# Attention inside a fused network: the four engines' lists of one step laid in another order

## The chip, the cores and the metric

The kernel runs on one core of a Trainium2 chip, as one launch. The metric is the device time in microseconds, the median of three runs. All times here are microseconds unless a row says ns. Five instruction streams run beside each other and meet only at semaphores: PE (TensorE), ACT (ScalarE), DVE (VectorE), POOL (GpSimd) and SP (SyncE, which only issues transfers). Each works off its own list in the order written.

## The reference, cut to what matters

The program is one layer of a network on x of shape 2 x 1024 x 256: attention, a quantised matrix product, and two mixtures of experts with a small attention between them. The change touches the first attention alone:

```python
xn = layernorm(x, g_in)
q = (xn @ Wq).reshape(b, n, H, DH).transpose(0, 2, 1, 3) * scale   # 16 heads of 64
kv = xn @ Wkv                                # one head of keys and values for all 16
k, v = (kv[..., :DH], kv[..., DH:])          # a null key and a null value are put in front
sim = jnp.einsum('bhid,bjd->bhij', q, k) + bias      # bias: 16 x 1024 x 1024
sim = jnp.where(causal_mask, neg, sim)       # and a mask over the keys
attn = jax.nn.softmax(sim, axis=-1)
out = jnp.einsum('bhij,bjd->bhid', attn, v).transpose(0, 2, 1, 3).reshape(b, n, INNER) @ Wo
```

All is float32. The kernel keeps that precision by splitting operands into a high and a low part where it uses the faster float32 matmul (scores and values), and uses plain float32 matmuls for transposes, queries and the projection.

## The kernel before, in words

**Steps.** The attention is 64 steps, eight rounds of eight. A round takes one batch and a pair of query tiles of 128 rows, a long one (8, 7, 6 or 5 blocks of 128 keys, by causality) and a short one (1, 2, 3 or 4 blocks), so each step has nine blocks. A step of a round is a pair of heads. Rounds 0 and 1 (blocks 8 and 1) are called kind A here, 2 and 3 (7 and 2) kind B, 4 and 5 (6 and 3) kind C, 6 and 7 (5 and 4) kind D.

**The work of step g.** *Query*: PE multiplies weights and x (L2581), ACT copies the high part out (`q_hi`, L2418), DVE the low part (`q_lo`, L2500), SP moves them to their places. *Scores 0 to 5*: six chunks of up to 512 keys (L2569, L2570); 0 and 1 are the long row's first head, 2 and 3 its second, 4 and 5 the short row's two heads. DVE adds the bias to each chunk and keeps the minimum (L2491). *Exponentials*: four on ACT (L2428, each with a small readout of its sum), long row's two heads, then short row's two. DVE inverts the sums; POOL scales the long row (L2370), ACT the short one (`normalise_short`, L2440, two instructions). *Slots 0 to 4*: one or two key blocks each; PE transposes them (`turn`, L2598), ACT copies the high part (`high`, L2400), DVE makes the low part (`low`, L2509), PE multiplies by the values (`weigh`, L2621, L2622). *Outputs 0 and 1* (long and short row): ACT copies half of the result out (`o_low`, L2409), DVE adds (L2526), PE projects (`project`, L2634). At a round's end a null weight is transposed (L2607) and projected (L2639), and ACT copies the round's result out (L2446); the next round's first projection waits for that copy (`y_out`).

**What sets the order.** Each engine's list is written out by hand as the body of `for g in BODIES`, with work of steps g-2 to g+4 in body g; nothing reorders it. Scores and query share two PSUM banks in turn (`s_ps`). `RING` numbers their writes in PE's order, and the write with number e waits until number e-2 has been read by DVE (`wait(pe, s_read, e - 1)`). Transposed slots go through three banks (`t_ps`).

Of the kernel before, what the change touches and what calls it, by code (L numbers as in the profile page):

```python
# [9 lines left out]
ALU = mybir.AluOpType  # L10
# [2150 lines left out]
BODIES = range(-QLEAD, STEPS + 3)  # L2161
# [7 lines left out]
def exists(g):  # L2169
    return 0 <= g < STEPS  # L2170
# [4 lines left out]
for _g in BODIES:  # L2175
    if exists(_g + LEAD):
        for _i in range(5):
            RING["s", _g + LEAD, _i] = len(RING)
    if FIRST_Q <= _g + QLEAD < STEPS:
        RING["q", _g + QLEAD] = len(RING)  # L2180
    if exists(_g + LEAD):
        RING["s", _g + LEAD, 5] = len(RING)
# [79 lines left out]
def attention_stage(nc, sbuf, psum, sem, bias, keep):  # L2262
# [4 lines left out]
    with ExitStack() as st:  # L2267
# [49 lines left out]
        with nc.Block(no_gpsimd_drain=True) as block:  # L2317
# [27 lines left out]
            def _(pool):  # L2345
# [26 lines left out]
                def null_weights(g):  # L2372
# [5 lines left out]
                    for unit, row in enumerate(x.rows):  # L2378
                        pool.wait_ge(inv_ready, units_done(g, unit))
                        pool.tensor_tensor(null_w[x.round % 2][:, unit, 2 * x.pair:2 * x.pair + 2], null_column(x, row),  # L2380
                                           inv_sum[:, x.set, unit, :], ALU.mult).then_inc(null_w_ready, 1)

                for g in BODIES:
                    null_weights(g + 1)
                    diagonal(g + 4)
                    normalise_long(g + 2, 1)
                    put_null(g + 4)
                    normalise_long(g + 3, 0)

            @block.scalar  # L2390
            def _(act):
# [57 lines left out]
                for g in BODIES:  # L2449
                    normalise_short(g)  # L2450
                    if long_slots(g - 1) == 4:
                        outputs(g - 1, 0)
                    high(g, 1)
                    exps(g + 1, 1, 1)
                    high(g, 2)
                    outputs(g - 1, 1)
                    exps(g + 2, 0, 0)
                    high(g, 3)
                    if g > 1 and g % PAIRS == 1:
                        result(g // PAIRS - 1)  # L2460
                    exps(g + 2, 0, 1)
                    query(g + 4)
                    exps(g + 2, 1, 0)
                    high(g, 4)
                    if long_slots(g) == 3:
                        outputs(g, 0)
                    high(g + 1, 0)

            @block.vector
            def _(dve):  # L2470
# [66 lines left out]
                for g in BODIES:  # L2537
                    low(g - 1, 4)
                    scores(g + 2, 0)
                    low(g, 0)  # L2540
                    outputs(g - 1, 0)
                    scores(g + 2, 1)
                    scores(g + 2, 2)
                    low(g, 1)
                    scores(g + 2, 3)
                    low(g, 2)
# [9 lines left out]
            def _(pe):  # L2556
# [86 lines left out]
                for g in BODIES:  # L2643
                    scores(g + 2, 0)
                    if long_slots(g - 2) == 3:
                        project(g - 2, 0)
# [516 lines left out]
```

## Time and profile before

| | |
|---|---|
| median of three runs | 1028.41 (1027.01 to 1036.54) |
| the profiled execution: time, span | 1030.71, 1028.9 |
| PE busy over the span (matmuls) | 910.3 (88%) |
| DVE, ACT, POOL busy over the span | 796.2 (77%), 734.4 (71%), 606.3 (59%) |
| attention: first and last `o_ps` matmul | 63 to 590 |
| granted TensorE clock from 60 to 580 | 1.00 of full speed |

A timeline row shows the start, the busy time, engine, line, operation, output and inputs, shapes, the count of instructions merged in the row, and in brackets the idle time before it and what ended it. Instructions of one engine overlap at their ends, so the cost of one in a stream is the distance from its start to the next one's start, called its lapse here. A matmul of plain float32 leaves two records.

### The profile page before, as it was taken

To read this page: it belongs to the slowest core of one execution; us is meant where nothing else is said; L and a number is where in the kernel's file an instruction comes from. 1 tells how busy PE (TensorE), PEld (TensorE's weight loads), DVE (VectorE), ACT (ScalarE), POOL (GpSimd) and SP (SyncE) were. 2 spreads that over 40 slices of the span, in tenths; PEclk is the share of its full clock that TensorE was granted. 3 is DMA by queue.
4 is the path that set the end of the run, shared out by engine and by line. 5 is a ranking of instruction groups with operands and counts; after the bars stand their busy time and mean duration, and the time that the engine had idled before them with its cause. 6 is when DMAs were issued, how large, how long until landed. Compare 5 with 4: busy or idle time off the path is not lost. (4 is left out here: it accounts for less than half of the span.)

```text
span 1028.9 us, 22426 instructions
## 1 busy us (share of the span) xinstructions
PE 910.3 (88%) x6180; PEld 814.0 (79%) x6180; DVE 796.2 (77%) x2324; ACT 734.4 (71%) x1651; POOL 606.3 (59%) x699
## 2 busy tenths in 40 slices
PE   7889999999999999999999948969966752699997
PEld 5569989989899999999999836769955552599996
DVE  7579989989899999999998889747657787244443
ACT  2278889889899999999999847425654742566663
POOL 2288878878687666665665454660266278154444
PEclk8899999999999999999999978888978875799999
DMA  9266656666666666666666240357862624254453
GB/s 309 53 188 185 189 179 189 191 182 188 183 188 193 186 202 193 198 192 185 190 187 188 86 153 6 122 143 215 255 210 62 221 94 163 68 82 78 75 84 48
DMA packets 111427, 162.14 MB, mean 158 GB/s; under 512 B 16201, under 2 KB 85193, under 8 KB 110282
## 3 DMA queue, kind: packets, MB, share of 16 engines
q1 hardware_dynamic: 100200, 140.56, 46.4%
q0 software_dynamic: 10224, 18.00, 8.3%
q10 hardware_dynamic: 882, 2.14, 0.7%
q8 instruction: 54, 0.88, 0.4%
q14 instruction: 67, 0.55, 0.2%
HBM read 110.31 MB, written 25.17 MB: 132 GB/s over the span
## 5 line engine op out<-in xcount | busy, mean ns | idle before, releaser
L2370 POOL TENSOR_SCALAR probs<-probs,inv_sum 128x1024 f32<-128x1024 f32 (+3 forms) x128 | 303.0, 2367 | 115.8 <-DVE inv_sum L2535 115.8
L2509 DVE TENSOR_TENSOR pT_lo<-t_ps,pT_hi 128x512 fp32r<-128x512 f32 (+1 forms) x320 | 202.6, 634 | 4.6 <-ACT pT_hi L2400 2.3
L2428 ACT ACTIVATE probs<-probs,neg_max 128x1025 f32<-128x1025 f32 (+7 forms) x256 | 197.1, 770 | 8.2 <-DVE neg_max L2491 8.1
L2400 ACT ACTIVATE pT_hi<-t_ps 128x512 fp32r<-128x512 f32 (+1 forms) x320 | 176.5, 552 | 31.4 <-PE t_ps L2598 13.6
L2491 DVE CUSTOM_DVE_ANT_0 probs<-s_ps,bias_set,neg_null 128x512 f32<-128x512 f32 (+3 forms) x256 | 164.8, 644 | 21.9 <-PE s_ps L2570 15.3
L2598 PE MATMUL t_ps<-ident,probs 128*128 128x128 f32 x1152 | 168.0, 273 | 1.4 <-POOL probs L2370 0.7
L2621 PE MATMUL o_ps<-pT_hi,values 128*128 128x256 f32 x576 | 163.9, 304 | 0.3 <-DVE pT_lo L2509 0.3
L2569 PE MATMUL s_ps<-k_hi,q_hilo 128*128 128x512 f32 (+3 forms) x384 | 150.9, 397 | 3.9 <-PEq L2750 1.4
L2622 PE MATMUL o_ps<-pT_lo,values 128*128 128x256 f32 x576 | 150.9, 282 | 0.0
L2598 PEld LDWEIGHTS t_ps<-ident,probs 128*128 128x128 f32 x1152 | 134.5, 141 | 9.1 <-POOL probs L2370 1.4
L2570 PE MATMUL s_ps<-k_lo,q_one 128*128 128x512 f32 (+3 forms) x384 | 133.7, 348 | 0.0
L2621 PEld LDWEIGHTS o_ps<-pT_hi,values 128*128 128x128 f32 x576 | 108.7, 189 | 7.2 <-DVE pT_lo L2509 0.5
L2622 PEld LDWEIGHTS o_ps<-pT_lo,values 128*128 128x128 f32 x576 | 109.2, 190 | 6.3
L1989 POOL DMA_INDIRECT out_dram<-yacc,xs x39 | 63.8, 1637 | 84.7 <-DVE yacc L2058 51.4
L170 POOL DMA_INDIRECT routed_rows<-rt_rows,rt_rows_at x64 | 76.2, 1191 | 50.8 <-DVE rt_rows_at L217 28.5
L2569 PEld LDWEIGHTS s_ps<-k_hi,q_hilo 128*128 128x128 f32 x384 | 72.9, 190 | 15.0 <-issue 5.3
L2634 PE MATMUL y_ps<-wo,oT 128*128 128x256 f32 x256 | 77.1, 383 | 3.0 <-ACT yacc L2446 2.6
L2491 DVE CUSTOM_DVE_ANT_0 probs<-s_ps,bias_set,part_max 128x512 f32<-128x512 f32 (+3 forms) x128 | 70.3, 549 | 10.8 <-PE s_ps L2570 7.5
L2570 PEld LDWEIGHTS s_ps<-k_lo,q_one 128*128 128x128 f32 x384 | 73.2, 191 | 1.8
L2002 ACT ACTIVATE w_qkv<-m_x_ps,ln_b,ln_w 128x128 f32<-128x128 f32 x78 | 31.4, 454 | 59.5 <-PE m_x_ps L2072 59.5
L2526 DVE TENSOR_TENSOR oT<-o_ps,o_low 64x128 f32<-64x128 f32 x256 | 71.5, 279 | 2.4 <-ACT o_low L2409 0.6
L2581 PE MATMUL s_ps<-xs,wq_all 128*128 128x128 f32 x496 | 65.9, 276 | 1.2 <-DVE neg_max L2491 1.2
(385 smaller groups left out, 2108.0 us busy)
## 6 DMA issues: line engine op xcount, KB each, us to landing
bias_set<-bias_dram SPq DMA_DIRECT2D x16, 1024.0 KB, 5.4
bias_set<-bias_dram SPq DMA_DIRECT2D x16, 896.0 KB, 5.3
bias_set<-bias_dram SPq DMA_DIRECT2D x16, 768.0 KB, 4.9
bias_set<-bias_dram SPq DMA_DIRECT2D x16, 640.0 KB, 4.7
q_hilo<-q_hi SPq DMA_DIRECT2D x128, 64.0 KB, 2.1
q_hilo<-q_lo SPq DMA_DIRECT2D x128, 64.0 KB, 2.0
q_one<-q_hi SPq DMA_DIRECT2D x128, 64.0 KB, 2.1
bias_set<-bias_dram SPq DMA_DIRECT2D x16, 512.0 KB, 5.8
```

Of the source, the lines that this page charges most:

```text
L170: pool.indirect_dma_start(routed_rows, bass.IndirectOffsetOnAxis(ap=rt.all_rows_at[:, j, k:k + 1], axis=0), rt.all_rows[:, j, :], None).th ...
L2370: pool.tensor_scalar(keys, keys, inv_sum[:, x.set, 0, h:h + 1], None, ALU.mult).then_inc(normed, 1)
L2400: act.activation(pT_hi[n % 3][:, 0:count, :], t_ps[TURNS["slot", n] % 3][:, 0:2 * P * count], ACT.Copy).then_inc(hi_out, 1)
L2428: act.activation(p, p, ACT.Exp, scale=-1.0, bias=neg_max[:, x.set, row.unit, h:h + 1], accum_out=row_sum[:, x.set, row.unit, h:h + 1]).the ...
L2491: dve.tensor_tensor_reduce(probs_row(x, row, h)[:, 1 + P * first:1 + P * (first + count)], s_ps[e % 2][:, 0:P * count], bias_row(x, row, h ...
L2509: dve.tensor_tensor(pT_lo[n % 3][:, 0:count, :], t_ps[TURNS["slot", n] % 3][:, 0:2 * P * count].rearrange("p (n q) -> p n q", n=count), pT ...
L2569: pe.matmul(s_ps[e % 2][:, 0:P * count], q_hilo[x.set][h][:, mine], k_hi[:, cols], start=True, stop=False)
L2570: pe.matmul(s_ps[e % 2][:, 0:P * count], q_one[x.set][h][:, mine], k_lo[:, cols], start=False, stop=True).then_inc(s_ready, 1)
L2598: last = pe.transpose(t_ps[at % 3][:, P * (2 * m + h):P * (2 * m + h) + P], probs_row(x, row, h)[:, 1 + P * (k + m):1 + P * (k + m) + P], ...
L2621: pe.matmul(o_ps[row.unit], v, pT_hi[n % 3][:, m, :], start=(k + m == 0), stop=False)
L2622: last = pe.matmul(o_ps[row.unit], v, pT_lo[n % 3][:, m, :], start=False, stop=(k + m == row.blocks - 1))
L2634: pe.matmul(y_ps[:, row.unit, :], oT[row.unit][:], wo[:, x.pair, :], start=first, stop=False, skip_group_check=True).then_inc(projected, 1)
```

## The change

The four bodies and `RING` are written in a new order; no instruction is added or taken away inside a step, and all waits have the same conditions. On PE, body g now has two stretches of plain float32 work: turn 4, project of step g-1's long row, turn 0 of the next step and turn 1 in one, and project of step g-2's short row, turns 2 and 3 and the query in the other. Before there were four (kinds A and B) or five (C and D). The query stands before scores 4, where it stood between scores 4 and 5. Scores 0 of a step come a body earlier, at its end. ACT, DVE and POOL follow with new lists.

```diff
 for _g in BODIES:
...
+    if exists(_g + 2):
+        RING["s", _g + 2, 3] = len(RING)
+    if FIRST_Q <= _g + 4 < STEPS:
+        RING["q", _g + 4] = len(RING)
+    if exists(_g + 2):
+        RING["s", _g + 2, 4] = len(RING)
+    if exists(_g + 2):
+        RING["s", _g + 2, 5] = len(RING)
+    if exists(_g + 3):
+        RING["s", _g + 3, 0] = len(RING)
...
 (ACT)
                 for g in BODIES:
-                    normalise_short(g)
                     if long_slots(g - 1) == 4:
                         outputs(g - 1, 0)
-                    high(g, 1)
-                    exps(g + 1, 1, 1)
+                    exps(g + 2, 0, 0)
                     high(g, 2)
                     outputs(g - 1, 1)
-                    exps(g + 2, 0, 0)
+                    query(g + 4)
+                    exps(g + 2, 0, 1)
                     high(g, 3)
...
-                    exps(g + 2, 0, 1)
-                    query(g + 4)
+                    if long_slots(g) == 3:
+                        outputs(g, 0)
                     exps(g + 2, 1, 0)
                     high(g, 4)
-                    if long_slots(g) == 3:
-                        outputs(g, 0)
                     high(g + 1, 0)
+                    normalise_short(g + 1)
+                    high(g + 1, 1)
+                    exps(g + 2, 1, 1)
 (DVE)
                 for g in BODIES:
-                    low(g - 1, 4)
-                    scores(g + 2, 0)
                     low(g, 0)
+                    scores(g + 2, 2)
                     outputs(g - 1, 0)
-                    scores(g + 2, 1)
-                    scores(g + 2, 2)
+                    scores(g + 2, 3)
                     low(g, 1)
-                    scores(g + 2, 3)
                     low(g, 2)
+                    query(g + 4)
                     scores(g + 2, 4)
+                    invert(g + 1, 1)
+                    invert(g + 2, 0)
                     outputs(g - 1, 1)
                     low(g, 3)
-                    query(g + 4)
-                    invert(g + 1, 1)
-                    invert(g + 2, 0)
                     scores(g + 2, 5)
+                    scores(g + 3, 0)
+                    low(g, 4)
+                    scores(g + 3, 1)
 (PE)
                 for g in BODIES:
-                    scores(g + 2, 0)
-                    if long_slots(g - 2) == 3:
-                        project(g - 2, 0)
+                    turn(g, 1)
+                    scores(g + 2, 1)
                     weigh(g - 1, 3)
-                    turn(g, 1)
-                    turn(g, 2)
-                    scores(g + 2, 1)
                     scores(g + 2, 2)
                     weigh(g - 1, 4)
+                    scores(g + 2, 3)
+                    project(g - 2, 1)
+                    turn(g, 2)
                     turn(g, 3)
-                    project(g - 2, 1)
-                    scores(g + 2, 3)
+                    query(g + 4)
+                    scores(g + 2, 4)
                     weigh(g, 0)
-                    scores(g + 2, 4)
-                    if long_slots(g - 1) == 4:
-                        project(g - 1, 0)
-                    turn(g, 4)
-                    query(g + 4)
                     weigh(g, 1)
                     scores(g + 2, 5)
                     weigh(g, 2)
+                    scores(g + 3, 0)
+                    turn(g, 4)
+                    project(g - 1, 0)
                     turn(g + 1, 0)
```

On PE, in a step of kind B, from the query to the score chunk that takes its bank two writes later. Names: `wq_all` marks the query, `o_ps` a weigh, `t_ps` a turn. Before, that chunk is scores 0 of the next body (512 keys), the last row here:

```order
1156 L2581 MATMUL s_ps<-xs,wq_all 128x128 [waits s_read]
...
1158 L2621 MATMUL o_ps<-pT_hi,values 128x256 [waits t_read]
...
1162 L2569 MATMUL s_ps<-k_hi,q_hilo_1 128x256 [waits s_read]
...
1164 L2621 MATMUL o_ps<-pT_hi,values 128x256 [waits t_read]
...
1168 L2598 MATMUL t_ps<-ident,probs 128x128 [waits t_read,normed]
...
1170 L2569 MATMUL s_ps<-k_hi,q_hilo_0 128x512 [waits s_read,q_in0]
```

Now it is scores 5 of the same body, again the last row:

```order
1147 L2588 MATMUL s_ps<-xs,wq_all 128x128 [waits s_read]
...
1149 L2576 MATMUL s_ps<-k_hi,q_hilo_0 128x256 [waits s_read]
...
1151 L2628 MATMUL o_ps<-pT_hi,values 128x256 [waits t_read,oT_ready]
...
1155 L2628 MATMUL o_ps<-pT_hi,values 128x256 [waits t_read]
...
1159 L2576 MATMUL s_ps<-k_hi,q_hilo_1 128x256 [waits s_read]
```

Between the query and that chunk there were two weighs, a chunk and a turn; there are now a chunk and two weighs.

On ACT, the same kind of step, from the copies of slot 0 to the query's copy. Names: `pT_hi` is a high, `o_low` an output, `probs<-probs,inv_sum` the short row's scaling, `row_sum` an exponential. The change:

```order
441 L2407 ACTIVATE pT_hi<-t_ps 128x512 [waits turn_ready,pv_done] x2
442 L2447 ACTIVATE probs<-probs,inv_sum 128x256 [waits inv_ready]
...
444 L2407 ACTIVATE pT_hi<-t_ps 128x512 [waits turn_ready,pv_done]
445 L2435 ACTIVATE probs,row_sum<-probs,neg_max 128x257 [waits s_read,null_put]
446 L2416 ACTIVATE o_low<-o_ps 64x256 [waits pv_done,oT_ready]
447 L2435 ACTIVATE probs,row_sum<-probs,neg_max 128x769 [waits s_read,null_put]
448 L2407 ACTIVATE pT_hi<-t_ps 128x512 [waits turn_ready,pv_done]
449 L2416 ACTIVATE o_low<-o_ps 64x256 [waits pv_done,oT_ready]
450 L2425 ACTIVATE q_hi<-s_ps 128x256 [waits s_ready,q_in2]
```

The query's copy moved: before, both of the long row's exponentials and high 3 stood ahead of it in the body as well; now one exponential stands ahead of it and the other behind.

## Rows read from the trace of the kernel before

**Rows 1.** Windows: span, then busy of PE, PEld, DVE, ACT, POOL, clock, DMA, GB/s
```profile
300.00:320.00 20.00, 20.00 (x152) 18.93 (x151) 19.30 (x63) 18.70 (x46) 15.40 (x19) 1.00 0.71 198
```

**Rows 2.** Timeline, ACT's copy of the query, one in each body (columns as told above)
```profile
74.37 0.37 ACT L2418 ACTIVATE q_hi<-s_ps 128x256 fp32r<-128x256 f32 x1
...
143.87 0.38 ACT L2418 ACTIVATE q_hi<-s_ps 128x256 fp32r<-128x256 f32 x1 [0.84 <-PE s_ps L2581]
...
268.79 0.38 ACT L2418 ACTIVATE q_hi<-s_ps 128x256 fp32r<-128x256 f32 x1
279.10 0.38 ACT L2418 ACTIVATE q_hi<-s_ps 128x256 fp32r<-128x256 f32 x1 [1.16 <-PE s_ps L2581]
...
311.30 0.38 ACT L2418 ACTIVATE q_hi<-s_ps 128x256 fp32r<-128x256 f32 x1
...
544.34 0.39 ACT L2418 ACTIVATE q_hi<-s_ps 128x256 fp32r<-128x256 f32 x1
```

**Rows 3.** Timeline, PE and its weight loads (PEld) at the end of a round
```profile
273.80 1.12 PE L2639 MATMUL y_ps<-null_wo,null_wT 16*128 16x256 f32 x4
...
276.97 0.30 PEld L2634 LDWEIGHTS y_ps<-wo,oT 128*128 128x128 f32 x2 [0.99 <-ACT yacc L2446]
```

**Rows 4.** Timeline, DVE and PE, the first query of the loop
```profile
52.23 0.42 DVE L2500 SCALAR_TENSOR_TENSOR q_lo<-s_ps,q_hi 128x256 fp32r<-128x256 f32 x1 [1.46 <-ACT q_hi L2418]
...
52.81 0.47 PE L2569 MATMUL s_ps<-k_hi,q_hilo 128*128 128x512 f32 x1 [0.91 <-DVE q_lo L2500]
```

**Rows 5.** Timeline, ACT in a step of kind B
```profile
304.88 0.60 ACT L2400 ACTIVATE pT_hi<-t_ps 128x512 fp32r<-128x512 f32 x1 [0.28 <-PE t_ps L2598]
305.38 0.89 ACT L2440 ACTIVATE probs<-probs,inv_sum 128x256 f32<-128x256 f32 x2
...
307.20 0.50 ACT L2428 ACTIVATE probs<-probs,neg_max 128x257 f32<-128x257 f32 x1
...
307.71 0.60 ACT L2400 ACTIVATE pT_hi<-t_ps 128x512 fp32r<-128x512 f32 x1
308.33 0.38 ACT L2409 ACTIVATE o_low<-o_ps 64x256 f32<-64x256 f32 x1
308.61 1.03 ACT L2428 ACTIVATE probs<-probs,neg_max 128x897 f32<-128x897 f32 x1
...
309.76 0.38 ACT L2400 ACTIVATE pT_hi<-t_ps 128x256 fp32r<-128x256 f32 x1
```

**Rows 6.** Timeline, PE in the same steps
```profile
304.19 0.60 PE L2598 MATMUL t_ps<-ident,probs 128*128 128x128 f32 x4
304.54 0.48 PE L2569 MATMUL s_ps<-k_hi,q_hilo 128*128 128x512 f32 x1
...
305.10 0.28 PE L2621 MATMUL o_ps<-pT_hi,values 128*128 128x256 f32 x1
...
309.27 0.59 PE L2634 MATMUL y_ps<-wo,oT 128*128 128x256 f32 x2
309.70 0.60 PE L2598 MATMUL t_ps<-ident,probs 128*128 128x128 f32 x4
310.14 1.06 PE L2581 MATMUL s_ps<-xs,wq_all 128*128 128x128 f32 x8
...
311.51 0.28 PE L2569 MATMUL s_ps<-k_hi,q_hilo 128*128 128x256 f32 x1
...
311.75 0.28 PE L2621 MATMUL o_ps<-pT_hi,values 128*128 128x256 f32 x1
...
312.23 0.60 PE L2598 MATMUL t_ps<-ident,probs 128*128 128x128 f32 x4
```

**Rows 7.** Timeline, DVE in a step of kind A
```profile
165.07 0.74 DVE L2491 CUSTOM_DVE_ANT_0 probs<-s_ps,bias_set,neg_null 128x512 f32<-128x512 f32 x1
...
165.74 0.68 DVE L2509 TENSOR_TENSOR pT_lo<-t_ps,pT_hi 128x512 fp32r<-128x512 f32 x1
166.35 0.74 DVE L2491 CUSTOM_DVE_ANT_0 probs<-s_ps,bias_set,part_max 128x512 f32<-128x512 f32 x1
```

More of the change, by code:

```diff
@@ L2160 @@
 QLEAD = 4
-BODIES = range(-QLEAD, STEPS + 3)
+BODIES = range(-5, STEPS + 3)
 MOVES = 16 * 6
@@ L2175 @@
 for _g in BODIES:
[L2176 to L2182, printed above, removed]
+    if exists(_g + 2):
+        RING["s", _g + 2, 1] = len(RING)
+    if exists(_g + 2):
+        RING["s", _g + 2, 2] = len(RING)
+    if exists(_g + 2):
+        RING["s", _g + 2, 3] = len(RING)
+    if FIRST_Q <= _g + 4 < STEPS:
+        RING["q", _g + 4] = len(RING)
+    if exists(_g + 2):
+        RING["s", _g + 2, 4] = len(RING)
+    if exists(_g + 2):
+        RING["s", _g + 2, 5] = len(RING)
+    if exists(_g + 3):
+        RING["s", _g + 3, 0] = len(RING)
 def scores_done(g):
@@ L2370, in normalise_long, with null_weights @@
                     pool.tensor_scalar(keys, keys, inv_sum[:, x.set, 0, h:h + 1], None, ALU.mult).then_inc(normed, 1)
-                def null_weights(g):
+                def null_weights(g, unit):
                     if not exists(g):
@@ L2377, in null_weights @@
                         pool.wait_ge(null_turned, x.round - 1)
[L2378 to L2381, printed above, removed]
+                    pool.wait_ge(inv_ready, units_done(g, unit))
+                    pool.tensor_tensor(null_w[x.round % 2][:, unit, 2 * x.pair:2 * x.pair + 2], null_column(x, x.rows[unit]),
+                                       inv_sum[:, x.set, unit, :], ALU.mult).then_inc(null_w_ready, 1)
                 for g in BODIES:
[L2384 to L2388, printed above, removed]
+                    null_weights(g + 3, 0)
+                    diagonal(g + 5)
+                    normalise_long(g + 3, 1)
+                    put_null(g + 5)
+                    null_weights(g + 3, 1)
+                    normalise_long(g + 4, 0)
             @block.scalar
@@ L2449, in _ @@
                 for g in BODIES:
-                    normalise_short(g)
                     if long_slots(g - 1) == 4:
                         outputs(g - 1, 0)
-                    high(g, 1)
-                    exps(g + 1, 1, 1)
+                    exps(g + 2, 0, 0)
                     high(g, 2)
                     outputs(g - 1, 1)
-                    exps(g + 2, 0, 0)
+                    query(g + 4)
+                    exps(g + 2, 0, 1)
                     high(g, 3)
-                    if g > 1 and g % PAIRS == 1:
-                        result(g // PAIRS - 1)
-                    exps(g + 2, 0, 1)
-                    query(g + 4)
+                    if g >= PAIRS and g % PAIRS == 1:
+                        result((g - 2) // PAIRS)
+                    if long_slots(g) == 3:
+                        outputs(g, 0)
                     exps(g + 2, 1, 0)
                     high(g, 4)
-                    if long_slots(g) == 3:
-                        outputs(g, 0)
                     high(g + 1, 0)
+                    normalise_short(g + 1)
+                    high(g + 1, 1)
+                    exps(g + 2, 1, 1)
             @block.vector
```

## The prediction

> **What bounds the kernel now.** I read the windows first. In a window in the middle of the attention PE is busy all 20 us, at the full clock, DVE 19.30 and ACT 18.70, POOL 15.40 [rows 1]. So three engines are within 7% of each other: PE sets the pace, but an order that makes PE wait for ACT or DVE has almost nothing to absorb it. Then the timeline of one instruction that comes once in a body, ACT's copy of the query: four bodies of kind B take 311.30 - 279.10 = 32.20, so 8.05 each, and a body at a round's end takes 279.10 - 268.79 = 10.31 [rows 2]. The reader should see that 48 bodies (10 to 57) take 544.34 - 143.87 = 400.47 and the eight before them 69.50 [rows 2]. Last the waits inside a body, where the question is what each hand-over costs between the engines [rows 3 to 7].
>
> **What the change can give on PE.** A stretch of plain work seems to cost something at its end: the first chunk after a turn lasts 0.56 for two products of 512 keys [rows 6], where later ones need 0.47 (an estimate: twice 0.235, the share of 512 columns in the 0.24 that two products of 256 take [rows 6]). But the turn ahead of it has a lapse of 0.35, and the turn ahead of the query 0.44 [rows 6]: what the chunk loses, 0.09, the turn has won. Two or three stretches fewer are worth nothing to 0.05 a body, and I take nothing.
>
> **What it gives at a round's end.** Before, the first projection of a new round follows the last one of the old round by a chunk, a weigh and a chunk, and its weight load sits 0.99 waiting for ACT's copy of the result [rows 3]. Now turns, query, two chunks, three weighs and a turn lie between, over 4 us, and ACT has the copy in its list behind high 3, so that wait goes, at the three ends ahead of a round of kind A or B. Such a body is then its normal PE work, 8.05, and the null products, 1.12 [rows 3]: 9.2.
>
> **What it takes: the query's way back.** The query's bank is written again two writes later, and for that DVE must have read it (q_lo), for which ACT must have copied it. Before, that next write was scores 0 of the next body; now it is scores 5 of the same one. I follow the loop that this closes, through one body of kind B. From PE's turn 0 to ACT's high 0 is 304.88 - 304.19 = 0.69 [rows 5, 6]. ACT then works its new list in order: high 0 0.50, the short row's scaling 0.79 (0.89 less the 0.10 by which the next one overlaps), high 1 0.50, the second short exponential 0.51 and 0.10 more because an output begins only after the end of what stands ahead of it (a high ahead of one has 0.62 in place of 0.50), output 0 0.28, the first long exponential 1.15, high 2 0.62, output 1 0.38 [rows 5]. That is 5.52 until the query's copy begins. The copy takes 0.38 [rows 2], q_lo begins 0.03 later and takes 0.42, and PE begins 0.16 after its end (52.81 - 52.65) [rows 4]: 0.99. From there PE does scores 5 0.24, weigh 2 0.48, the next scores 0 0.47, turn 4 0.44, a projection 0.43 [rows 6]: 2.06, and reaches the next turn 0. The loop is 5.52 + 0.99 + 2.06 = 8.57, against 8.05 now, and no part of it lies beside another. Nothing else in a body is later than this: scores 5 holds everything behind it on PE, and all others wait for PE.
>
> The other kinds differ by their sizes. An exponential costs (1.03 - 0.50) / 5 = 0.106 for each 128 keys [rows 5], the scaling twice that. Kind C: scaling +0.21, short exponential +0.11 - 0.10, long exponential -0.11, no output 0 there -0.28, on PE scores 5 +0.12 and turn 4 of one block -0.22: 8.30. Kind D: +0.42, +0.11, -0.21, -0.28, high 2 of one block -0.22, on PE nearly nothing: 8.39. In kind A the ACT loop is short (8.1) and another is longer: PE's scores 1 to DVE, and there scores 1, low 0, scores 2, output 0, scores 3, low 1, low 2, q_lo. With 0.67 for a chunk of 512 and 0.61 for a low or an output [rows 7] that is 3 x 0.67 + 4 x 0.61 + 0.42 + 0.16 = 5.03; on PE from scores 5 to turn 0 1.84 (turn 4 of one block, 0.22), turns 0 and 1 0.79, scores 1 0.56 and its tail 0.34 (a turn's 0.69 less its 0.35 [rows 5, 6]): 8.56.
>
> **The sum.** Bodies 10 to 57 hold 6 of kind A, 16 of B, 16 of C and 10 of D: 51.4 + 137.1 + 132.8 + 83.9 = 405.2. Six of them carry null products; there PE comes to scores 5 late by 1.1 and the stall is hidden, so they are 9.2, 4.7 more in all; six null turns of two transposes are 6 x 0.22 = 1.3. Together 411.2 against 400.47: **+10.7**. The eight bodies before become 8 x 8.56 + 0.22 + 0.64 = 69.3 against 69.50. The start and the end of the loop have few queries and I count them as even. The profiled execution took 1030.71, so 1041; it stands 2.3 above the median of the runs, and on their scale the sum is 1028.4 + 10.5 = 1039.
>
> Terms that no row shows: whether ACT's losses around an output stay where it stands between other neighbours. Without all of them (0.10, 0.12 and 0.12 a body) kind B is 8.23, C and D lose 0.24, and the sum falls to about +1; with 0.07 more for scores 5's own first product and 0.10 more in the hand-overs, over 46 bodies, it rises to +18. I take the rows as they stand, since an output has such neighbours in both lists. POOL's and SP's lists cost nothing: POOL has 4.6 of 20 us free [rows 1], the long row's two scalings begin after the inversions and end over 1 us ahead of the turn that needs them, and a query's transfers have some 9 us until scores 0 as before; if that cover went, PE would stand at turn 0 or scores 0 instead.
>
> The Trainium skill, "TensorE: Matmul & The Clock Gate" (Part 2, step 1), says that TensorE pulls a weight load ahead of matmuls in flight. By it the load for scores 5 would be done while the weigh runs, and about 0.1 of the 0.16 behind q_lo would go: 0.1 x 46 = 4.6 less, +6. The trace disagrees where a wait is involved: the weight load itself was the one that waited, 0.99 [rows 3].
>
> **The rivals.**
> (1) The query's way back is hidden, and only the ends of rounds are left: faster. It needs ACT to reach the query's copy when PE is done with the query, which means that ACT is not bound to turn 0. PE's own time from the query's start to scores 5 is 0.81 (its 1.06 less the overlap) + 0.24 + 2 x 0.48 = 2.0 [rows 6]; the bare chain is 1.06 until the query's end, 0.10 until ACT can copy, and 0.99, so 2.15 [rows 2, 4, 6]. So even an ACT that stands ready leaves 0.1 in kinds A and B, and from there it decides by ACT's delay. For it: ACT has 1.3 of 20 us free [rows 1]. Against it: eight ACT instructions stand between high 0 and the copy. Gain 10.31 - 9.2 = 1.1 at three ends of rounds, and 0 to 2.8 of the bare 0.1 back in 28 bodies: 1025 to 1028.
> (2) The weight load is ahead, all else as forecast: 1034.
> (3) The loops are longer: DVE's scores 0 now wait for turn 4, with low 4 and scores 1 behind them. In kind B that loop is 0.6 us shorter than the one above; with hand-overs 0.1 longer at six places it draws level and disturbs it. Price about 0.2 a body: +9 more, 1047.
> (4) The fewer stretches are worth what the 0.09 of a first chunk looks like, and nothing waits: 2.5 x 0.09 x 64 = 14 less, and 4 for the ends, 1010. The turns' lapses speak against it.
>
> **Chances and range.** Forecast (loops as the rows give them, 1031 to 1045) 0.64; rival 1 0.17; rival 2 0.06; rival 3 0.10; rival 4 0.03. One per cent, about what a measurement of this kernel can tell from no change, is 10.3, so the forecast sits on that bound: slower takes over half of its 0.64, 0.35, and all of rival 3, 0.45; faster by more has rival 4 and a little for what none of these holds, 0.05; within 1% the rest, 0.50. The range takes in most of rival 1 and the forecast's upper end: 1024 to 1046; the likeliest case alone 1031 to 1045.
>
> **What would show it.** In the trace after, the weight load or matmul of scores 5 (L2576, 256 keys in kind B) should wait for DVE's q_lo (L2507) in nearly every body of 2 to 57, 0.3 to 0.5 each; ACT's copies of the query should be 8.5 apart in A and B, 8.3 to 8.4 in C and D; the wait for `yacc` should be gone, and PE's busy share of the attention fall below 97%. If q_lo is always read before PE gets to scores 5, the forecast is wrong and rival 1 or 4 stands; if the copies are 8.8 apart with the wait at scores 0 or turn 0, rival 3.

## The result, and the profile after

The changed kernel takes **1041.06** (17 runs, 1038.27 to 1047.94) against 1029.66 of the kernel before (17 runs, 1025.03 to 1036.54): a ratio of 1.0116, 95% interval 1.0097 to 1.0136. The forecast was 1039 in 1024 to 1046, with 0.50 for within 1% and 0.45 for slower; it came out slower by 1.2%, with an interval that begins just under 1%. The profiled execution of the change took 1041.19, its span 1039.4.

The window in the middle of the attention, as [rows 1] shows it for before (span, then busy of PE, PEld, DVE, ACT, POOL, clock, DMA, GB/s):

```profile
300.00:320.00 20.00, 19.76 (x142) 17.89 (x141) 18.51 (x56) 16.87 (x42) 14.53 (x20) 1.00 0.60 173
```

PE looks as busy as before, 19.76 of 20, but its rows in 20 us fell from 152 to 142, and ACT and DVE lost 1.8 and 0.8 of busy time. Short waits between matmuls hardly show in PE's busy time, because the profile models the ends of matmuls; the count shows them. From 80 to 580 PE is busy 493.76 of 500 (99%; 495.26 before), so the sign "below 97%" was not seen. So the lapses come next, the same copies of the query as in [rows 2]:

```profile
71.21 0.39 ACT L2425 ACTIVATE q_hi<-s_ps 128x256 fp32r<-128x256 f32 x1
...
141.37 0.39 ACT L2425 ACTIVATE q_hi<-s_ps 128x256 fp32r<-128x256 f32 x1 [0.33 <-PE s_ps L2588]
...
271.55 0.39 ACT L2425 ACTIVATE q_hi<-s_ps 128x256 fp32r<-128x256 f32 x1
280.91 0.39 ACT L2425 ACTIVATE q_hi<-s_ps 128x256 fp32r<-128x256 f32 x1
...
315.27 0.39 ACT L2425 ACTIVATE q_hi<-s_ps 128x256 fp32r<-128x256 f32 x1
...
554.09 0.38 ACT L2425 ACTIVATE q_hi<-s_ps 128x256 fp32r<-128x256 f32 x1 [0.54 <-PE s_ps L2588]
```

Bodies 10 to 57 take 554.09 - 141.37 = 412.72 against 400.47, four bodies of kind B (315.27 - 280.91) / 4 = 8.59 each against 8.05, the body with null products before them 9.36 against 10.31. The whole difference of the two spans, by stretches:

| stretch | before | change | difference | forecast |
|---|---|---|---|---|
| start to the first copy of a query in the loop | 51.82 | 50.09 | -1.7 | 0 |
| from there to body 2 | 22.55 | 21.12 | -1.4 | 0 |
| bodies 2 to 9 | 69.50 | 70.16 | +0.7 | -0.2 |
| bodies 10 to 57 | 400.47 | 412.72 | +12.2 | +10.7 |
| from there to the last copy of a result | 48.58 | 51.01 | +2.4 | 0 |
| the rest of the program | 435.98 | 434.30 | -1.7 | 0 |
| sum | 1028.9 | 1039.4 | +10.5 | +10.5 |

In bodies 2 to 57, where the granted clock is 1.00 in both profiles, the change takes 482.88 against 469.97: 12.9 more. The rest of the sum lies outside them.

What PE's weight loads waited for between 80 and 580, the wait of [rows 3] among it (us in all, times, the longest). Before:

```profile
PEld y_ps L2634 <- ACT yacc L2446: 3.2, 3, 1.2
PEld t_ps L2607 <- issue: 3.0, 6, 0.6
```

In the change:

```profile
PEld s_ps L2576 <- DVE q_lo L2507: 6.7, 27, 0.3
PEld t_ps L2605 <- DVE pT_lo L2516: 6.1, 7, 1.2
...
PEld y_ps L2641 <- ACT yacc L2453: 0.3, 1, 0.3
```

The first line of the change is the query's way back: the waits are 0.24 to 0.33 long in kind B and 0.16 to 0.19 in A, and none is listed in plain bodies of C and D. The third is the wait of a round's first projection, 3.2 in three places before and nearly gone. The second, at turn 1 behind a null turn, was not in the forecast; before, the null turn itself (L2607) had waits, 3.0 in six places. A body of kind B, ACT first (answering to [rows 5]), then PE and DVE where the loop closes ([rows 4, 6]):

```profile
301.82 0.60 ACT L2407 ACTIVATE pT_hi<-t_ps 128x512 fp32r<-128x512 f32 x1 [0.27 <-PE t_ps L2605]
...
304.50 1.03 ACT L2435 ACTIVATE probs<-probs,neg_max 128x897 f32<-128x897 f32 x1
...
305.65 0.60 ACT L2407 ACTIVATE pT_hi<-t_ps 128x512 fp32r<-128x512 f32 x1
306.27 0.38 ACT L2416 ACTIVATE o_low<-o_ps 64x256 f32<-64x256 f32 x1
306.67 0.39 ACT L2425 ACTIVATE q_hi<-s_ps 128x256 fp32r<-128x256 f32 x1
```

```profile
301.13 1.04 PE L2605 MATMUL t_ps<-ident,probs 128*128 128x128 f32 x8
...
305.86 1.28 DVE L2516 TENSOR_TENSOR pT_lo<-t_ps,pT_hi 128x512 fp32r<-128x512 f32 x2
307.09 0.42 DVE L2507 SCALAR_TENSOR_TENSOR q_lo<-s_ps,q_hi 128x256 fp32r<-128x256 f32 x1
...
307.57 0.19 PEld L2576 LDWEIGHTS s_ps<-k_hi,q_hilo 128*128 128x128 f32 x1 [0.33 <-DVE q_lo L2507]
...
309.72 0.71 PE L2605 MATMUL t_ps<-ident,probs 128*128 128x128 f32 x5
```

From turn 0 to ACT's copy 306.67 - 301.13 = 5.54 (forecast 5.52), from there to scores 5 0.90 (0.99), from scores 5 to the next turn 0 2.15 (2.06): 8.59. The loop is there with all three parts. In C its parts are 5.22, 0.89 and 2.05, in D 5.23, 0.91 and 2.15. There too scores 5 begins only 0.06 to 0.08 after q_lo's end, so it is the same wait, too short to be listed. In A the forecast's other loop, over DVE's list, is there: from turn 0 to DVE's scores 1 1.70 (1.69 forecast), from there to scores 5 4.90 (5.03), from scores 5 to turn 0 1.90 (1.84). In B, DVE is hardly ahead of it: q_lo starts as low 2 ends, 0.42 after the copy.

### The profile page after: what moved, and what is told of

Same layout as the page of the kernel before. It is cut to its first block and busy times, and to the rows that moved or that the text cites. A ratio compares the mean times of both kernels' runs of the same rounds, so it can differ in the third digit from the quotient of the medians.

```text
span 1039.4 us, 22432 instructions
## 1 busy us (share of the span) xinstructions
PE 916.7 (88%) x6180; PEld 810.7 (78%) x6180; DVE 806.3 (78%) x2324; ACT 735.1 (71%) x1651; POOL 607.7 (58%) x699
## 5 line engine op out<-in xcount | busy, mean ns | idle before, releaser
L2516 DVE TENSOR_TENSOR pT_lo<-t_ps,pT_hi 128x512 fp32r<-128x512 f32 (+1 forms) x320 | 199.8, 634 | 10.2 <-ACT pT_hi L2407 7.6
L2498 DVE CUSTOM_DVE_ANT_0 probs<-s_ps,bias_set,neg_null 128x512 f32<-128x512 f32 (+3 forms) x256 | 161.7, 645 | 2.0 <-PE s_ps L2577 1.3
L2605 PE MATMUL t_ps<-ident,probs 128*128 128x128 f32 x1152 | 159.1, 273 | 4.4 <-DVE pT_lo L2516 4.4
L2605 PEld LDWEIGHTS t_ps<-ident,probs 128*128 128x128 f32 x1152 | 136.8, 141 | 29.4 <-DVE pT_lo L2516 6.1
L2576 PE MATMUL s_ps<-k_hi,q_hilo 128*128 128x512 f32 (+3 forms) x384 | 148.3, 386 | 6.7 <-DVE q_lo L2507 1.5
L2628 PE MATMUL o_ps<-pT_hi,values 128*128 128x256 f32 x576 | 151.9, 288 | 1.0 <-DVE pT_lo L2516 0.9
L2629 PE MATMUL o_ps<-pT_lo,values 128*128 128x256 f32 x576 | 148.0, 281 | 0.0
L2368 POOL COPY probs<-neg_null 128x2 f32<-128x2 f32 x128 | 19.5, 187 | 168.2 <-PE t_ps L2605 155.2
```

Source lines behind the costliest of these rows:

```text
L2498: dve.tensor_tensor_reduce(probs_row(x, row, h)[:, 1 + P * first:1 + P * (first + count)], s_ps[e % 2][:, 0:P * count], bias_row(x, row, h ...
L2516: dve.tensor_tensor(pT_lo[n % 3][:, 0:count, :], t_ps[TURNS["slot", n] % 3][:, 0:2 * P * count].rearrange("p (n q) -> p n q", n=count), pT ...
L2576: pe.matmul(s_ps[e % 2][:, 0:P * count], q_hilo[x.set][h][:, mine], k_hi[:, cols], start=True, stop=False)
L2605: last = pe.transpose(t_ps[at % 3][:, P * (2 * m + h):P * (2 * m + h) + P], probs_row(x, row, h)[:, 1 + P * (k + m):1 + P * (k + m) + P], ...
L2628: pe.matmul(o_ps[row.unit], v, pT_hi[n % 3][:, m, :], start=(k + m == 0), stop=False)
L2629: last = pe.matmul(o_ps[row.unit], v, pT_lo[n % 3][:, m, :], start=False, stop=(k + m == row.blocks - 1))
```

## The experiments

All ratios are to the kernel before, run on the same chip beside them. Lapses of a plain body, read as above from the profile of each (A to D are the kinds); a single run has no ratio:

| kernel | A | B | C | D | median | ratio |
|---|---|---|---|---|---|---|
| before | 8.18 | 8.05 | 8.04 | 8.17 | 1029.66 | 1 |
| forecast of the change | 8.56 | 8.57 | 8.30 | 8.39 | 1039 | |
| the change | 8.51 | 8.59 | 8.16 | 8.28 | 1041.06 | 1.0116 |
| scores 5 behind weigh 2 | 8.27 | 8.35 | 7.98 | 8.28 | 1032.91 | 1.0033 |
| and scores 4 a weigh later | 8.25 | 8.35 | 7.98 | 8.34 | 1032.04 | 1.0034 |
| before, query alone moved | 9.09 | 8.72 | 9.02 | 9.15 | 1078.19 (one run) | |
| copy done twice | 8.67 | 8.87 | 8.43 | 8.56 | 1061.56 (one run) | |
| before, a stretch less | 8.17 | 8.05 | 8.03 | 8.18 | 1029.51 | 1.0001 |
| second projection as before | 8.50 | 8.58 | 8.15 | 8.28 | 1039.31 | 1.0083 |

**1. Scores 5 behind weigh 2** (on the change, PE alone).

```diff
-                    scores(g + 2, 5)
                     weigh(g, 2)
+                    scores(g + 2, 5)
                     scores(g + 3, 0)
```

> The changed kernel with one pair of steps exchanged on PE: weigh 2 ahead of scores 5, so that the query's bank is asked for 0.48 us later in a body; every other list is as in the change. Theory (the loss is the query's way back, which holds PE at scores 5): PE's part of that loop falls from 2.06 to 1.58, so kind B goes from 8.59 towards 8.1, until the next loop binds (low 2 to weigh 2, and scores 3 to scores 4), some 8.25 to 8.3; kind A 8.51 to 8.2, C 8.16 to 8.0 to 8.05, D 8.28 to 8.17. Over the bodies 2 to 57 that is 12 to 13 less: 1028. Rival (PE is simply slower in the new order, through the places of the pieces): the copies of the query stay 8.5 to 8.6 apart in A and B, 1041.

1032.91, ratio 1.0033 (1.0015 to 1.0051): 8 of the 11 us are back by the exchange of two steps on one engine; bodies 2 to 57 take 475.02, so 7.9 of their 12.9 are back. A, B and C fell as expected. D did not, and two rows of it show why:

```profile
502.04 0.43 DVE L2507 SCALAR_TENSOR_TENSOR q_lo<-s_ps,q_hi 128x256 fp32r<-128x256 f32 x1 [0.39 <-ACT q_hi L2425]
502.38 0.74 DVE L2498 CUSTOM_DVE_ANT_0 probs<-s_ps,bias_set,neg_null 128x512 f32<-128x512 f32 x1
```

In D, DVE itself waits 0.39 for ACT's copy, and its scores 4 stands behind q_lo. PE's scores 0 takes the bank of scores 4, and waits 0.29 for it: the same way back, over the next bank.

**2. Scores 4 one weigh later as well.**

```diff
-                    scores(g + 2, 4)
                     weigh(g, 0)
+                    scores(g + 2, 4)
                     weigh(g, 1)
```

> The changed kernel with scores 5 behind weigh 2, as in the exchange that gave 1033, and scores 4 also one weigh later on PE: weigh 0, scores 4, weigh 1, weigh 2, scores 5, scores 0 of the next list. In that exchange a body of kind B took 8.35, of which scores 4 stood 0.16 on PE behind DVE's scores 3, and A, C, D took 8.27, 7.98, 8.28. Theory (what is left over 8.05 in kind B is that wait and nothing on PE itself): weigh 0's 0.24 covers it, B 8.13 to 8.2, the others as they were, 1030. Rival (in kind B ACT's list binds as well, since its turn 0 follows at once): B stays 8.3 to 8.35, 1033.

1032.04, ratio 1.0034 (1.0013 to 1.0054), B 8.35 still: a miss. The rival has the number but not the reason. PE's weight loads show no wait in this body any more, and yet it goes at DVE's pace:

```profile
290.23 1.28 DVE L2516 TENSOR_TENSOR pT_lo<-t_ps,pT_hi 128x512 fp32r<-128x512 f32 x2
291.46 0.43 DVE L2507 SCALAR_TENSOR_TENSOR q_lo<-s_ps,q_hi 128x256 fp32r<-128x256 f32 x1
291.81 0.47 DVE L2498 CUSTOM_DVE_ANT_0 probs<-s_ps,bias_set,neg_null 128x256 f32<-128x256 f32 x1
```

```profile
290.97 0.38 PE L2628 MATMUL o_ps<-pT_hi,values 128*128 128x256 f32 x1
...
291.57 0.39 PE L2628 MATMUL o_ps<-pT_hi,values 128*128 128x256 f32 x1
...
292.44 0.47 PE L2576 MATMUL s_ps<-k_hi,q_hilo 128*128 128x512 f32 x1
```

Weigh 1 starts at 290.97 and weigh 2 at 291.57, each 0.05 to 0.06 after the end of a low (290.23 + 0.69 = 290.92 and 290.23 + 1.28 = 291.51; one low lasts 0.69), and scores 0 starts 0.16 after DVE's scores 4. The first product of the two weighs lasts 0.38 instead of 0.28, which may be why the view lists no wait. By these rows DVE's list from scores 1 to scores 4 is the next bound in B, as in A; no run tested that alone.

**3. The query alone moved** (on the kernel before; PE and DVE, ACT's list as it was).

```diff
                     weigh(g, 0)
+                    query(g + 4)
                     scores(g + 2, 4)
...
                     turn(g, 4)
-                    query(g + 4)
...
```

> The kernel before with the query alone moved on PE and on DVE to the place ahead of scores 4, so that scores 5 of the same body take its bank; ACT's list is as before, with the copy of the query behind high 3 and both long exponentials. Theory (the copy's place in ACT's list and the bank's next writer make a loop): from turn 0 to the copy ACT needs 311.30 - 304.19 = 7.11, the way back 0.99, then scores 5 0.24 and weigh 2 0.48: 8.82 in kind B against 8.05, and as much in the others; some 0.75 x 50 bodies more, 1055 to 1080, with PE's wait at scores 5. Rival (the moved query costs nothing by itself, the loss of the change is its other parts'): 1030.

1078.19, B 8.72, the others 9.0 to 9.15, with PE's weight load waiting 0.34 to 0.39 for q_lo in the bodies of kind B. The move alone costs 48 us (one run). In the change ACT's copy stands 5.54 behind turn 0 in place of 7.11, but 2.15 of PE's work follow in the loop where 0.72 were summed here, so B is only 0.13 shorter in the change. A, C and D are 0.6 to 0.9 shorter there; no run shows which of the new lists does that.

**4. The copy done twice** (on the change).

```diff
+                    act.activation(tiles.q_spare[g % 2][:], s_ps[e % 2][:, 0:2 * P], ACT.Copy, scale=DH ** -0.5)
                     act.activation(q_hi[g % 2][:], s_ps[e % 2][:, 0:2 * P], ACT.Copy, ...
```

> The changed kernel with ACT copying the query twice, the first time into a spare place that nobody reads: 0.28 to 0.38 more on ACT ahead of the copy that counts, nothing on the other engines. Theory (kind B is held by the loop over ACT's list, kind A by one over DVE's, with 8.1 of 8.5 on ACT): B 8.59 + 0.28 to 0.38 = 8.87 to 8.97, A 8.51 to 8.55; C and D, whose loops go over ACT too, +0.25 to 0.38. In all 42 bodies of B, C and D of the 48 in the middle, 11 to 16 more: 1052 to 1057. Rival (all kinds wait on DVE, and ACT has room): 1041 to 1043.

B, C and D grew by 0.28, 0.27 and 0.28, one copy's lapse: they are held over ACT's list. A grew by 0.16, more than expected: by that its ACT loop is only 0.12 shorter than its DVE loop, not 0.4 (8.1 for 8.5). Bodies 10 to 57 take 425.05, 12.3 more, within what was expected; the single run's 1061.56 is over it, with a lower mean clock (see the end).

**5. A stretch of plain work less** (on the kernel before).

```diff
-                    if long_slots(g - 2) == 3:
-                        project(g - 2, 0)
                     weigh(g - 1, 3)
+                    if long_slots(g - 2) == 3:
+                        project(g - 2, 0)
                     turn(g, 1)
```

> The kernel before with one stretch of plain work less: in the kinds C and D the lone first projection, which stands between scores 0 and weigh 3, is put behind weigh 3, beside the turn. 26 bodies of the 48 in the middle have it, 32 of all. Theory (a stretch less is worth nothing to 0.05 a body): 0 to 1.6 less, 1028 to 1030. Rival (each stretch costs the 0.09 that the first chunk after one takes more): 0.09 x 32 = 2.9 less, 1027, and more if the projection's own time between the chunk and the weigh shrinks too.

1029.51, ratio 1.0001 (0.9981 to 1.0022), C 8.03 and D 8.18 as before. A stretch less is worth nothing, as forecast, and rival 4 has nothing to stand on.

**6. The second projection back behind turn 3** (on the change).

```diff
-                    project(g - 2, 1)
                     turn(g, 2)
                     turn(g, 3)
+                    project(g - 2, 1)
```

> The changed kernel with its third part alone undone: the second projection stands behind turn 3 again (turns 2 and 3, the projection, then the query), instead of ahead of turn 2. The plain pieces are the same in number. Theory (of the three parts this one gives and takes nothing in a plain body, and the wait for the copied result stays away, since the next round's first projection still stands 4 us later, behind turn 4): lapses of 8.51, 8.59, 8.16 and 8.28 within 0.05, no wait for yacc beyond the one of 0.3, 1040 to 1042. Rival (the place ahead of the turns is what took the wait for yacc away, or what holds ACT's high 2 up by 0.43): the ends ahead of A and B grow by up to 1.0 each, 1044, or the plain bodies shrink by 0.1 and more, 1035.

1039.31, ratio 1.0083 (1.0053 to 1.0114), all lapses within 0.05, and the wait for the copied result as rare as in the change (0.3, once). So that part of the change by itself gives and takes nothing, and the wait went by other parts. The first projection's new place behind turn 4 is the likely one, but no run moved it alone, and it is not enough by itself: in experiments 9, 10 and 12, which keep that place, the wait is back.

**7. The null turn, later** (on the change: behind turn 1 of the next step).

```diff
     TURNS["slot", _n] = len(TURNS)
-    if (_n + 1) % (SLOTS_A_STEP * PAIRS) == 0:
-        TURNS["null", _n // (SLOTS_A_STEP * PAIRS)] = len(TURNS)
+    if null_after(_n) is not None:
+        TURNS["null", null_after(_n)] = len(TURNS)
...
```

> The changed kernel with the turn of a round's null weights moved: it stands behind turn 1 of the next step, no longer between turn 4 and turn 0. Theory (a null turn takes a bank of the two that the turns share, so that turn 1 has to wait for ACT's and DVE's reading of turn 4, which is what makes the first of the two bodies at a round's end 9.2 to 9.4 long in place of the 8.2 to 8.6 of its kind): that body loses about 0.6 at seven ends, 4 us in all, 1037, and the wait of 0.5 to 0.75 at turn 1 is gone. Rival (the length is the null products' own 1.12 of work and the null turn's 0.22): the two bodies of a round's end keep their sum of 18.4 to 19.1, 1041.

(There are three banks for the turns, not two: a turn waits until the third one before it has been read.) 1048.71, ratio 1.0193 (1.0159 to 1.0228): 8 us slower than the change, a miss. The null turn now waits itself, and it still takes a bank: turn 3 needs the one of turn 1, where without a null turn it would need that of turn 0, and so starts 0.05 after the end of DVE's low 1 (273.36 + 0.69 = 274.05):

```profile
269.48 0.38 PE L2623 MATMUL t_ps<-ident,null_w 128*16 128x128 f32 x2 [0.38 <-DVE pT_lo L2525]
...
274.10 0.44 PE L2614 MATMUL t_ps<-ident,probs 128*128 128x128 f32 x2 [1.45 <-DVE pT_lo L2525]
```

```profile
273.36 0.69 DVE L2525 TENSOR_TENSOR pT_lo<-t_ps,pT_hi 128x512 fp32r<-128x512 f32 x1
```

**8. The null turn, earlier** (on the change: ahead of turn 4, at a round's end with the long row's projection between; DVE's copy of it ahead of scores 5).

```diff
                     scores(g + 3, 0)
+                    null_turn(g)
+                    if g % PAIRS == PAIRS - 1:
+                        project(g - 1, 0)
                     turn(g, 4)
-                    project(g - 1, 0)
+                    if g % PAIRS != PAIRS - 1:
+                        project(g - 1, 0)
...
```

> The changed kernel with the null turn put ahead of turn 4 on PE, DVE's copy of it ahead of its scores 5, and at a round's end alone the first projection ahead of turn 4 too. Theory (a body with a null turn is 0.6 to 1.0 too long because turn 1 has to wait until DVE's low 4 has read turn 4's bank, while DVE does two chunks and low 4 one after another; now turn 1 needs the bank of the null turn, which DVE has read over 1 us earlier): that wait, 0.5 to 0.75 each, is gone at seven ends, 4 to 5 us less, 1036 to 1037. Rival (a null turn costs its bank wherever it stands, as the place behind turn 1 of the next step did, where the bodies grew by 1.2 to 1.5): the wait comes back at turn 4 for low 3, 1040 to 1042.

The seven bodies with a null turn fall by 3.8 in all (0.04 to 0.88 each); turns 4, 0 and 1 run in one go:

```profile
264.72 0.38 PE L2610 MATMUL t_ps<-ident,null_w 128*16 128x128 f32 x2
264.94 0.60 PE L2653 MATMUL y_ps<-wo,oT 128*128 128x256 f32 x2
265.37 1.47 PE L2625 MATMUL t_ps<-ident,probs 128*128 128x128 f32 x12
```

The median, though, is 1041.18, ratio 1.0126 (1.0092 to 1.016). Its four runs have mean granted clocks of 0.924 to 0.932, most of the change's 17 runs 0.934 to 0.939. At like clocks it is faster: 1041.46 at 0.927 and 1040.91 at 0.929 against 1044.67 to 1047.94 at 0.926 and 1045.38 at 0.929. Bodies 2 to 57 take 478.56 for 482.88. So the gain in the bodies is shown; in the whole time only these few runs at like clocks point to it.

**9 to 12. Further in the same direction.** Experiment 9 has edits 1 and 8, ACT's copy of the query ahead of output 1, and DVE's output 0 behind scores 3. Experiment 10 adds scores 1 ahead of turn 0. Experiment 12 is 9 without the move of output 0. Experiment 11 is the kernel before with its second projection and null products ahead of turn 1 at a round's end, and ACT's copy of the result ahead of the first long exponential. What experiment 9 adds to edits 1 and 8:

```diff
...
                     high(g, 2)
+                    query(g + 4)
                     outputs(g - 1, 1)
-                    query(g + 4)
...
-                    outputs(g - 1, 0)
                     scores(g + 2, 3)
+                    outputs(g - 1, 0)
```

> The changed kernel with scores 5 behind weigh 2, the null turn ahead of turn 4, ACT's copy of the query one place earlier (ahead of output 1), and DVE's output 0 one place later (behind scores 3). Theory (with scores 5 out of the way, DVE's list from scores 1 to scores 4 holds PE in A and B, 8.27 and 8.35, with 0.14 in it that output 0 waits for ACT's o_low; in D, 8.28, q_lo waits 0.39 for ACT's copy, which stands 0.4 behind high 2 for output 1): A 8.13, B 8.21, C at most 7.98, D 8.0, and a round's end 0.55 less each. Against the 1033 of the exchange alone that is 11 less: 1022, faster than both. Rival (these bodies are as long as PE's own work, whose first products after each weigh's wait run longer): A 8.27, B 8.35, only the ends and D are won, 1026 to 1029.

> The kernel of the four edits (scores 5 behind weigh 2, null turn ahead of turn 4, ACT's copy of the query ahead of output 1, DVE's output 0 behind scores 3) with scores 1 put ahead of turn 0 on PE too, so that DVE finds it when low 4 is done; one stretch of plain work more in a body. Theory (DVE's list holds PE in A and B, and DVE sits 0.23 before scores 1 there): B 0.15 to 0.23 less than without it, 8.0 to 8.05, where PE's own work binds; A likewise; C and D the same to 0.1 longer, since the turns come 0.4 later to ACT. 1018 to 1020. Rival (the turns that come later lengthen the loop over ACT's list, 5.5 from turn 0 to the copy, by as much): B 8.2 to 8.5 and C, D longer by 0.1 to 0.4, 1025 to 1035.

> The changed kernel with three edits: scores 5 behind weigh 2, the null turn ahead of turn 4, ACT's copy of the query ahead of output 1. DVE's output 0 stays where the change has it (moving it made scores 3 follow scores 2 at once, which costs DVE 0.2). Theory: the bodies of the exchange alone (A 8.27, B 8.35, C 7.98), D 8.1 to 8.2, and 0.5 less at seven ends: from the first body to the last 543 to 544 against 548 of the exchange alone, and 1028 to 1029 in the median. Rival (what the null turn's place wins in the bodies is not seen in the whole time, as in the run of that edit alone, 1041): 1032 to 1033.

Nine: 1036.22, ratio 1.0063 (1.004 to 1.0086), A 8.56, B 8.40: not faster than edit 1 alone (bodies 2 to 57 take 476.52 for 475.02). In B, DVE's scores 3 now follows scores 2 at once, and needs its minimum:

```profile
292.90 0.74 DVE L2498 CUSTOM_DVE_ANT_0 probs<-s_ps,bias_set,neg_null 128x512 f32<-128x512 f32 x1
...
293.87 0.62 DVE L2498 CUSTOM_DVE_ANT_0 probs<-s_ps,bias_set,part_max 128x384 f32<-128x384 f32 x1 [0.22 <-DVE part_max L2498]
```

Twelve: 1032.38, ratio 1.0042 (1.0018 to 1.0066). B 8.30 and D 8.17, but A 8.56: there ACT, asked for the copy earlier, stands 0.36 for PE's query, and the sum of the exponential behind it comes late to DVE:

```profile
159.47 0.39 ACT L2425 ACTIVATE q_hi<-s_ps 128x256 fp32r<-128x256 f32 x1 [0.36 <-PE s_ps L2594]
...
161.43 0.17 DVE L2547 RECIPROCAL inv_sum<-row_sum 128x2 f32<-128x2 f32 x1 [0.61 <-ACT probs L2435]
```

Bodies 2 to 57 take 475.01, as with edit 1 alone. What the null turn's place wins is lost again in A and at the ends: the wait for the copied result is back, as it is in 9 and 10. No run shows which of the edits together bring it back:

```profile
PEld y_ps L2653 <- ACT yacc L2453: 2.5, 5, 0.9
```

Ten: 1070.95, ratio 1.0411 (1.0378 to 1.0443), B 8.89. Scores 1 needs the bank of scores 5, which DVE reads late in its list; turns 0 and 1 now wait behind it, and a loop over both lists is closed:

```profile
304.00 0.48 DVE L2498 CUSTOM_DVE_ANT_0 probs<-s_ps,bias_set,neg_null 128x256 f32<-128x256 f32 x1
...
304.54 0.19 PEld L2582 LDWEIGHTS s_ps<-k_hi,q_hilo 128*128 128x128 f32 x1 [0.55 <-DVE neg_max L2498]
...
305.69 0.60 ACT L2407 ACTIVATE pT_hi<-t_ps 128x512 fp32r<-128x512 f32 x1 [1.03 <-PE t_ps L2625]
```

Eleven, on the kernel before (its part on PE):

```diff
...
                     weigh(g - 1, 3)
+                    if g % PAIRS == 1:
+                        project(g - 2, 1)
                     turn(g, 1)
...
```

> The kernel before, with one thing moved at a round's end alone: the second projection, with the null products behind it, stands ahead of turn 1 instead of behind turn 3, and ACT's copy of the result stands ahead of the first long exponential instead of behind high 3. Theory (at the three ends ahead of a round of kind A or B the first projection's weight load waits 0.8 to 1.0 for ACT's copy of the result): that wait goes, the bodies of 10.55, 10.30 and 10.31 become 9.2 to 9.4, the other four ends stay, 3.0 to 3.5 less: 1026. Rival (the wait only moves: scores 1 come later to DVE and the turns later to ACT, by the 1.5 of products ahead of them, and weigh 0 or turn 4 waits instead): these bodies stay above 10, and the other four ends grow, 1029 to 1033.

1029.68, ratio 1.001 (0.9991 to 1.0029). The three bodies fell by 0.2 to 0.3 only, the other four grew by 0.43 to 0.76: the rival. With 1.6 of products ahead of turns 1 and 2, ACT stands 1.71 and DVE 1.69 in one of those four. The wait for the copied result fell from 3.2 to 1.7 and is still in all three places. None of these kernels (9 to 12) beats the kernel before.

## Why the prediction held, and where it was off

**The query's way back** is the cause, as forecast. It is in the rows with its three parts (5.54, 0.90 and 2.15 for 5.52, 0.99 and 2.06). Taking 0.48 off its last part gave 8 us back, adding a copy to its first part added one copy's lapse, and the move without the new lists cost 48. A was forecast at 8.56 and took 8.51, B at 8.57 and took 8.59. The sign named for it, a wait of 0.3 to 0.5 at scores 5 in nearly every body, was seen in A and B alone and smaller, 27 waits of 0.16 to 0.33; in C and D only the starts show it.

**Kinds C and D** were over-sized, 8.30 for 8.16 and 8.39 for 8.28. The prediction left open whether ACT's losses around an output stay where they stand, and "without all of them" it had C and D 0.24 lower. Part of that came true: it charged the first long exponential with 1.15 less the smaller row, but 1.15 belongs to one that follows an output. In C none stands ahead, and it takes 0.92 (1.04 forecast); ACT's part is 5.22, not 5.35. In D it is 5.23, not 5.34.

**A round's end** is the step that failed: "six null turns of two transposes are 6 x 0.22 = 1.3". That priced PE's work and not the bank. A null turn takes the next of three banks, so turn 1 has to wait for DVE's reading of turn 4, where otherwise that of turn 3 would do:

```profile
265.59 0.60 PE L2605 MATMUL t_ps<-ident,probs 128*128 128x128 f32 x4
266.70 0.66 PE L2605 MATMUL t_ps<-ident,probs 128*128 128x128 f32 x4 [0.51 <-DVE pT_lo L2516]
```

```profile
265.28 0.75 DVE L2498 CUSTOM_DVE_ANT_0 probs<-s_ps,bias_set,neg_null 128x512 f32<-128x512 f32 x1
...
265.96 0.69 DVE L2516 TENSOR_TENSOR pT_lo<-t_ps,pT_hi 128x512 fp32r<-128x512 f32 x1
```

Turn 1 starts 0.05 after the end of low 4 (265.96 + 0.69 = 266.65), which stands behind scores 5 and scores 0 on DVE. The bodies with a null turn are 8.9 to 9.5 where 8.5 to 8.8 was forecast, those with null products 9.1 to 9.6 for 9.2. In bodies 10 to 57 the plain lapses alone sum to 6 x 8.51 + 16 x 8.59 + 16 x 8.16 + 10 x 8.28 = 401.9 (forecast 405.2), and the ends add 412.7 - 401.9 = 10.8 (forecast 6.0). Of these 10.8 the six bodies with a null turn have 5.1 (forecast 1.3), those with null products 5.7 (4.7). Experiment 8, which has turn 1 wait for the null turn's bank in place of turn 4's, takes 3.8 of such time back in seven bodies. Two errors of 3.3 and 4.8 with opposite signs left a sum that was 1.5 off: that part of the match is luck.

The null turn was not free before either. It stood between turn 4 and the query there and waited itself for DVE's reading of turn 2, the third turn before it; the bodies with it took 8.38 to 8.84, where plain ones of their kind took 8.0 to 8.2:

```profile
259.31 0.38 PE L2607 MATMUL t_ps<-ident,null_w 128*16 128x128 f32 x2 [0.31 <-DVE pT_lo L2509]
```

**The wait for the copied result** went, as forecast; experiment 6 rules out the second projection's place as the reason, and that it was the first projection's new place is not shown. **The plain pieces** were worth nothing, as forecast (experiment 5).

**The rivals.** Rival 1 needed ACT to stand ready when PE is done with the query. ACT's copy begins 0.63 after the query's end in B, 0.33 in C and 0.34 in D. In A it is 0.14, nearly the bare 0.10, but there DVE's list comes to q_lo late. Rival 2, the weight load pulled ahead, seems half there and is not. Scores 5 begins 0.06 after q_lo's end (307.09 + 0.42 = 307.51), not the 0.16 of [rows 4], which is the 0.09 that the way back is shorter. But its first product then lasts 0.38, where the same product had 0.28 before [rows 6], so PE's part is longer by as much. The Trainium skill, "TensorE: Matmul & The Clock Gate" (Part 2, step 1), says that TensorE pulls weight loads ahead of matmuls in flight. The trace shows no such gain where the load itself has the wait: it stood 0.33 for q_lo, and the product behind it ran 0.10 longer. Rival 3 wanted lapses of 8.8 with the wait at scores 0 or turn 0; there are none. Rival 4 fell with experiment 5.

**The whole time** agrees with the forecast in part by luck too. In the two profiles the start of the loop came 1.7 earlier and the program's rest took 1.7 less, outside the change and within what the clock does there from run to run (last section). From the loop's first copy of a query to the last copy of a result the change takes 13.9 more, where the forecast had 10.5; the -1.4 at the loop's beginning and the +2.4 at its end were counted as even, and no experiment takes them apart. Runs at like clocks say the same: at a mean granted clock of 0.936 five runs of the change took 1039.44 to 1041.07, and six of the kernel before, taken beside the experiments, 1022.59 to 1025.49. That is some 15 us, where the medians differ by 11.

## What to carry to other kernels

Before an instruction is moved, look up who writes its bank next: the move sets the time until that writer, and the reader's list on the other engine has to fit in it; here the place of one step between them was worth 8 us of 11. Price an extra transpose by the bank it takes from the next ones too, and not by its own work alone. In this kernel, with three engines within 7% of each other, removing one loop uncovered the next one 0.1 to 0.3 below, so edits that each shorten a list did not add up.

## What was not expected of the hardware

The mean granted clock of an execution and its time go together: the change's 17 runs reach from 1038.27 at 0.937 to 1047.94 at 0.926, 6.6 for each 0.01 by a straight line. From 80 to 580 the clock is 1.00 in the profiles of both; they differ outside, as between 10 and 20 us in the profiles of before (0.66) and of the change (0.83). So a comparison of 4 us between two kernels needs like clocks or a stage with the same clock.

Between 80 and 580 two falls were seen, both in experiment 5's profile. At a round's end PE stood 1.07 for the copied result and went on at half the clock for some 3 us (windows, the clock is the third from the right). Two rounds later it stood 0.79 and the clock fell again; at the end between them it also stood 0.79, and the clock stayed at 1.00:

```profile
141.00:142.00 1.00, 1.00 (x7) 1.00 (x6) 0.32 (x1) 0.08 (x1) 0.31 (x2) 0.50 0.39 123
142.00:143.00 1.00, 1.00 (x6) 1.00 (x6) 0.00 (x0) 0.00 (x0) 0.00 (x0) 0.50 0.00 0
143.00:144.00 1.00, 1.00 (x8) 1.00 (x7) 0.46 (x3) 0.85 (x4) 0.00 (x0) 0.59 0.00 0
144.00:145.00 1.00, 1.00 (x10) 1.00 (x10) 0.79 (x5) 0.30 (x1) 0.81 (x1) 1.00 0.00 0
...
276.00:280.00 4.00, 3.37 (x15) 3.14 (x16) 1.84 (x6) 1.59 (x5) 0.30 (x2) 0.62 0.71 264
```

The two bodies took 11.74 instead of 10.55 and 11.81 instead of 10.31. In the kernel before the same waits of 1.07 and 0.79 stood at the same places, and the clock stayed at 1.00. The level of 0.50 is 1.2 GHz, the other 2.4; the Trainium skill, "TensorE: Matmul & The Clock Gate" (Part 1), says that the level is set by how busy PE has been recently. The falls behind idle time agree with that; the same waits without a fall show that the wait alone does not decide it. A wait of about 1 us on PE was thus followed by a further loss of 1.2 and 1.5 in one execution and by none in the other.
